# Bounded indirect loads of expert weights, and a new order for attention's rows, constants, splits and the MLP's beginning

## The edit

The indirect load of an extra block's weights gets a bound, so that rows of an expert number of 8 or more are out of range, and the number is no longer limited to 7. GpSimd's constants and its clearing of the values move into the phase before; the residual's scale, then the query rows and the key rows come ahead of its remainders. ScalarE places half of the keys' remainders and makes the values' high parts before it splits the first MLP unit, and VectorE makes that unit's up and down remainders between the maxima of the scores. TensorE makes half of the first up product inside attention's last steps, and the next unit's gate before the modulation is added. VectorE takes over the gate remainder of the second unit from GpSimd, and the modulation's rows and stack are written with fewer operations.

```diff
@@ -623,37 +623,54 @@
+    def products(self, pe, u, q, which, k, chunks=range(DC)):
+
+        g, n, p = self.g, self.tokens, buffer_of(self.items[u])
+        more = self.mod is not None and which == 0
+        to = g["bank"][:, 2 * (q % 2) + which, k * n:(k + 1) * n]
+        for d in chunks:
+            at = (which * DC + d) * UH + (q % self.groups + k) * P
+            for m, (w, a) in enumerate(((g["w_hi"], self.xT_hi), (g["w_hi"], self.xT_lo), (g["w_lo"], self.xT_hi))):
+                last = pe.matmul(to, w[p][:, at:at + P], a[:, d, :], start=d + m == 0 and (k == 0 or not more),
+                                 stop=d == DC - 1 and m == 2 and not more)
+        return last
+
+    def modulate(self, pe, u, q):
+
+        b_stack, m_stack = self.mod
+        n = self.tokens
+        for k in range(self.chunks):
+            at = u * UH + (q % self.groups + k) * P
+            last = pe.matmul(self.g["bank"][:, 2 * (q % 2), k * n:(k + 1) * n], b_stack[:, at:at + P], m_stack[:],
+                             start=False, stop=k == self.chunks - 1)
+        self.g_ps.mark(last)
+
+    def gate_ready(self, pe, u, q):
+        pe.wait_ge(self.g["gate_l"], self.items[u] + 1)
+        self.sil_r.wait(pe, q - 1)
+
+    def up_ready(self, pe, u, q):
+        pe.wait_ge(self.g["up_l"], self.items[u] + 1)
+        self.hid_r.wait(pe, q - 1)
+
+    def up_group(self, pe, u, q):
+        self.up_ready(pe, u, q)
+        for k in range(self.chunks):
+            last = self.products(pe, u, q, 1, k)
+        self.u_ps.mark(last)
+
     def gate_up_group(self, pe, u, q, between=None):
-        g, n, item = self.g, self.tokens, self.items[u]
...
+        self.gate_ready(pe, u, q)
+        for k in range(self.chunks):
+            last = self.products(pe, u, q, 0, k)
+        if self.mod is not None:
+            self.modulate(pe, u, q)
+        else:
+            self.g_ps.mark(last)
+        if between is not None:
+            between()
+        self.up_group(pe, u, q)
@@ -848,8 +865,7 @@
         step(dve.reduce_sum(self.expert[:], self.ahead[:], AX))
-        step(dve.tensor_scalar(self.expert[:], self.expert[:], float(E_ - 1), float(P), ALU.min, ALU.mult))
-        self.places_r.mark(dve.tensor_scalar(self.weights_at[:], self.expert[:], self.part[:, 0:1], None, ALU.add))
+        self.places_r.mark(dve.tensor_scalar(self.weights_at[:], self.expert[:], float(P), self.part[:, 0:1], ALU.mult, ALU.add))
@@ -907,7 +923,8 @@
             out=g["raw"][raw_of(u)][:], out_offset=None, in_=g["i"]["moe_w"].rearrange("u p w -> (u p) w"),
-            in_offset=bass.IndirectOffsetOnAxis(ap=self.routing.weights_at[:, b:b + 1], axis=0)).then_inc(raw_arrived(g, u)[0], 16)
+            in_offset=bass.IndirectOffsetOnAxis(ap=self.routing.weights_at[:, b:b + 1], axis=0),
+            bounds_check=E_ * P - 1, oob_is_err=False).then_inc(raw_arrived(g, u)[0], 16)
@@ -1635,10 +1652,12 @@
         root(1)
+        g["at_constants"](pool, step)
         norm(0)
...
         root(3)
+        g["at_clear"](pool, step)
         norm(2)
@@ -1734,6 +1753,8 @@
+UP_AHEAD = HEADS + LAG + PRODUCT + 1
+
@@ -1901,9 +1922,7 @@
-    def constants(pool):
-        step = linked(pool, g["pool_chain"])
-
+    def constants(pool, step):
         step(pool.memset(sel[:], 0.0))
@@ -1922,23 +1941,10 @@
+    g["at_clear"], g["at_constants"] = clear_values, constants
+
     def gpsimd(pool):
         step = linked(pool, g["pool_chain"])
-        clear_values(pool, step)
-        pool.wait_ge(ml["a_h"], 1)
-        pool.tensor_tensor(ml["A_split"][:, :, 1, :], att.A[:], ml["A_split"][:, :, 0, :].bitcast(F32), ALU.subtract)\
-            .then_inc(ml["a_l"], 1)
-        constants(pool)
-        att.value_weights_lo(pool)
-
-        pool.wait_ge(att.wqk_l, QK_PARTS)
-        pool.wait_ge(att.wu_p, 2)
-        pool.dma_start(K[KQ:KQ + SLOTS + 2].rearrange("p e n -> p (e n)"), i["key_rows"].bitcast(F32R)).then_inc(rows_in, 16)
-
-        pool.wait_ge(att.wu_l, 1)
-        gate_lo(pool, g, MLP_FIRST)
-        pool.wait_ge(q_p, GB)
-        pool.dma_start(Q[KQ:KQ + SLOTS].rearrange("p e n -> p (e n)"), i["query_rows"].bitcast(F32R)).then_inc(rows_in, 16)
@@ -1950,6 +1956,17 @@
         last.then_inc(ml["residual"], 1)
+        pool.wait_ge(q_p, GB)
+        pool.dma_start(Q[KQ:KQ + SLOTS].rearrange("p e n -> p (e n)"), i["query_rows"].bitcast(F32R)).then_inc(rows_in, 16)
+        pool.wait_ge(att.wqk_l, QK_PARTS)
+        pool.wait_ge(att.wu_p, 2)
+        pool.dma_start(K[KQ:KQ + SLOTS + 2].rearrange("p e n -> p (e n)"), i["key_rows"].bitcast(F32R)).then_inc(rows_in, 16)
+
+        att.value_weights_lo(pool)
+        pool.wait_ge(ml["a_h"], 1)
+        pool.tensor_tensor(ml["A_split"][:, :, 1, :], att.A[:], ml["A_split"][:, :, 0, :].bitcast(F32), ALU.subtract)\
+            .then_inc(ml["a_l"], 1)
+        gate_lo(pool, g, MLP_FIRST)
@@ -2117,6 +2134,10 @@
                 product(due(s, LAG + PRODUCT))
+            if s == UP_AHEAD:
+                pe.wait_ge(mx_r, SLOTS * HEADS)
+                g["ml_units"].up_ready(pe, 0, 0)
+                g["ml_units"].products(pe, 0, 0, 1, 0)
@@ -2151,13 +2172,11 @@
             keys_hi(1, o)
-        gate_up_hi(act, g, MLP_FIRST)
-        down_hi(act, g, MLP_FIRST)
+        act.wait_ge(k_l, 2 * GB)
+        for j in range(2):
+            place(act, K, 2, k_lo, j, k_in[j])
         act.wait_ge(ml["hat_p"], 1)
         act.activation(haT[:], bank[0:2 * RK, 5, 0:NO], ACT.Copy).then_inc(ml["hat_r"], 1)
-        act.wait_ge(k_l, 2 * GB)
-        for j in range(GH):
-            place(act, K, 2, k_lo, j, k_in[j])
         act.wait_ge(v_0, 1)
@@ -2169,6 +2188,10 @@
             values_hi(kt)
+        for j in range(2, GH):
+            place(act, K, 2, k_lo, j, k_in[j])
+        gate_up_hi(act, g, MLP_FIRST)
+        down_hi(act, g, MLP_FIRST)
@@ -2237,8 +2260,6 @@
             keys_lo(1, o)
-        up_lo(dve, g, MLP_FIRST)
-        down_lo(dve, g, MLP_FIRST)
@@ -2292,6 +2313,10 @@
                 maximum(s)
+            if s == 1:
+                up_lo(dve, g, MLP_FIRST)
+            if s == 2:
+                down_lo(dve, g, MLP_FIRST)
             if due(s, TURN_MAX, GB) is not None:
@@ -2333,7 +2358,7 @@
-    m_stack, m_hi = (g["over"]("ml_m_" + name, [96, NO], F32R, "xT_lo", k * NO) for k, name in enumerate(("stack", "hi")))
+    m_stack = g["over"]("ml_m_stack", [96, NO], F32R, "xT_lo")
@@ -2349,7 +2374,8 @@
     units = Units(sem, "ml", g, range(MLP_FIRST, MLP_FIRST + MLP_UNITS), OWN, (ml["xT_hi"], ml["xT_lo"]),
-                  lambda u, t: tg[:, 3:4], mod=(ml["b_stack"], m_stack, turn_modulation, modulation_ready), before=g["moe"])
+                  lambda u, t: tg[:, 3:4], mod=(ml["b_stack"], m_stack), before=g["moe"])
+    g["ml_units"] = units
@@ -2362,7 +2388,7 @@
     def gpsimd(pool):
-        for u in range(1, MLP_UNITS):
+        for u in range(2, MLP_UNITS):
             gate_lo(pool, g, MLP_FIRST + u)
@@ -2372,15 +2398,26 @@
         act.wait_ge(mt_p, 1)
-        act.activation(m_hi[:], bank[0:96, 6, 0:NO], ACT.Copy).then_inc(mh_r, 1)
+        act.activation(m_stack[:], bank[0:96, 6, 0:NO], ACT.Copy).then_inc(mh_r, 1)
         units.split_down(act, 1)
...
-        pe.wait_ge(g["at_max"], SLOTS * HEADS)
-        units.gate_up(pe, 0)
-        for u in range(MLP_UNITS):
+        units.u_ps.mark(units.products(pe, 0, 0, 1, 1))
+        units.gate_ready(pe, 0, 0)
+        units.products(pe, 0, 0, 0, 0)
+        turn_modulation(pe)
+        units.products(pe, 0, 0, 0, 1)
+        units.gate_ready(pe, 1, 1)
+        units.products(pe, 1, 1, 0, 0)
+        modulation_ready(pe)
+        units.modulate(pe, 0, 0)
+        units.products(pe, 1, 1, 0, 1)
+        units.modulate(pe, 1, 1)
+        units.up_group(pe, 1, 1)
+        units.down(pe, 0)
+        for u in range(1, MLP_UNITS):
             if u + 1 < MLP_UNITS:
@@ -2388,14 +2425,15 @@
+        gate_lo(dve, g, MLP_FIRST + 1)
         dve.wait_ge(th_r, 1)
-        step(dve.scalar_tensor_tensor(m_rows[:, :, 0, 0:RK], mod[:], MOD_SCALE, ml["ha"][:], ALU.mult, ALU.mult))
-        dve.tensor_copy(m_rows[:, :, 1, 0:RK], m_rows[:, :, 0, 0:RK])
-        dve.tensor_copy(m_rows[:, :, 2, 0:RK], m_rows[:, :, 0, 0:RK]).then_inc(m_r, 1)
+        for k in range(SLOTS):
+            last = dve.scalar_tensor_tensor(m_rows[:, k, :, 0:RK], mod[:, k].unsqueeze(1).broadcast_to([P, 3, RK]), MOD_SCALE,
+                                            ml["ha"][:, k].unsqueeze(1).broadcast_to([P, 3, RK]), ALU.mult, ALU.mult)
+        last.then_inc(m_r, 1)
         up_lo(dve, g, MLP_FIRST + 1)
         dve.wait_ge(mh_r, 1)
-        dve.tensor_copy(m_stack[0:64], m_hi[0:64].bitcast(F32))
-        dve.tensor_tensor(m_stack[64:96], bank[64:96, 6, 0:NO], m_hi[64:96].bitcast(F32), ALU.subtract)\
+        dve.tensor_tensor(m_stack[64:96], bank[64:96, 6, 0:NO], m_stack[64:96].bitcast(F32), ALU.subtract)\
            .then_inc(ms_r, 1)
```

(2 more changed lines are left out.)

## What the kernel has to compute

```python
def _L0_ffn_ref(hidden_states, router_w, w_gate, w_up, w_down, sw_gate, sw_up, sw_down):
    # x: (2048, 512), E = 8 experts, TOP_K = 2, H = 256; shared expert: 512
    probs = softmax(x @ router_w)
    topk_w, topk_idx = top_k(probs, TOP_K); topk_w = topk_w / sum(topk_w)
    y = (silu(x @ w_gate[e]) * (x @ w_up[e])) @ w_down[e]          # for each expert e
    return sum over the chosen e of topk_w * y + (silu(x @ sw_gate) * (x @ sw_up)) @ sw_down

def _L1_ffn_ref(hidden_states, ln1_w, ln2_w, Wq, Wk, Wv, Wo, A, B, W_in_base, W_up_base, W_down):
    # (4, 512, 512), 16 heads of 32, R = 16, F_ = 2048
    x = _rmsnorm(hidden_states, ln1_w)
    attn = _attention(x, Wq, Wk, Wv, Wo)                            # causal
    mod = MOD_SCALE * tanh(attn @ A)
    h = _rmsnorm(residual, ln2_w)
    gate = silu(h @ W_in_base.T + mod * (h @ A) @ B)
    up = h @ W_up_base.T
    return residual + (gate * up) @ W_down.T

x = x + tanh(g_xattn[0]) * _L0_xattn_ref(ctx_512, _layernorm(x), ...)
x = x + tanh(g_ffn[0]) * _L0_ffn_ref(_layernorm(x), ...)
x = x + tanh(g_xattn[1]) * _L1_xattn_ref(_layernorm(x), ctx_512, ...)
x = x + tanh(g_ffn[1]) * _L1_ffn_ref(_layernorm(x), ...)
```

## Baseline

| | us |
|---|---|
| time, median of 3 runs (lowest to highest) | 411.58 (409.77 to 411.79) |
| profiled execution, its own time | 409.13 |
| span of its slowest core (core 4) | 407.4 |
| spans of all cores | 400.0 to 407.4 |
| TensorE busy | 301.8 (74%) |
| VectorE busy | 295.3 (72%) |
| ScalarE busy | 221.4 (54%) |
| GpSimd busy | 139.3 (34%) |

### Profiler output for the unedited kernel

The page is one execution under the profiler, slowest core; times in us unless marked ns, Lnnn a source line. Parts: engine busy times, 40 slices in busy tenths (PEclk is TensorE's granted clock), DMA queues, the critical chain, the costliest instruction groups (busy, mean ns, idle before and its releaser), DMA issues.

```text
span 407.4 us, 5439 instructions; the slowest of 8 cores (400.0 to 407.4 us)
## 1 busy us (share of the span) xinstructions
PE 301.8 (74%) x1758; PEld 256.3 (63%) x1758; DVE 295.3 (72%) x653; ACT 221.4 (54%) x400; POOL 139.3 (34%) x302
## 2 busy tenths in 40 slices
PE   3500004589999888597968688975689989999996
PEld 1200004448887777476757566964579989999995
DVE  0799999738689999578844789565488865866654
ACT  2689996452746654464667255471057856455420
POOL 4377771432501354124212512566015021323300
PEclk9955555669999999899998699998589998999999
DMA  6799500171499999749975644369402076461001
GB/s 142 260 347 270 194 1 0 58 230 49 180 246 325 314 294 327 248 130 300 318 246 172 177 129 182 80 142 191 84 22 47 2 227 239 162 244 62 0 2 51
DMA packets 18796, 68.17 MB, mean 167 GB/s; under 512 B 3930, under 2 KB 4762, under 8 KB 15130
## 3 DMA queue, kind: packets, MB, share of 16 engines
q1 hardware_dynamic: 16224, 51.41, 41.3%
q0 software_dynamic: 2352, 15.37, 12.2%
q10 hardware_dynamic: 192, 1.05, 1.3%
HBM read 52.32 MB, written 10.75 MB: 155 GB/s over the span
## 4 chain that ended last, share of the span: by engine, by line
PE 51%; DVE 20%; DMA 15%; issue 5%; ACT 5%; POOL 2%; SPq 0%; ACTq 0%; POOLq 0%; DVEq 0%
PE bank L644 17%; DVE gr_junk L565 8%; PE bank L674 8%; DMA outputs_by_expert<-bl_out 4%; PE bank L965 3%; PE bank L2090 3%; PE bank L1969 3%; DMA at_w<-in_query_rows 3%; DMA unit_raw<-in_moe_w,ro_weights_at 3%; DMA at_raw<-in_WkT 3%; PE bank L1012 2%; DVE unit_lo L281 2%; PE bank L2048 2%; DMA at_raw<-in_Wv 2%; PE bank L442 2%
## 5 line engine op out<-in xcount | busy, mean ns | idle before, releaser
L281 DVE TENSOR_TENSOR unit_lo<-unit_raw,unit_hi 128x1024 fp32r<-128x1024 f32 x65 | 91.1, 1439 | 9.9 <-ACT unit_hi L272 4.8
L272 ACT ACTIVATE unit_hi<-unit_raw 128x1024 fp32r<-128x1024 f32 x50 | 50.1, 1055 | 6.1 <-DMA unit_raw<-in_moe_w,ro_weights_at 6.1
L281 POOL TENSOR_TENSOR unit_lo<-unit_raw,unit_hi 128x1024 fp32r<-128x1024 f32 x10 | 25.0, 2503 | 59.8 <-ACT unit_hi L272 59.7
L451 PE MATMUL bank<-ident,gr_sim 128*128 128x128 f32 x32 | 6.6, 400 | 50.2 <-DVE gr_sim L587 50.2
L451 PEld LDWEIGHTS bank<-ident,gr_sim 128*128 128x128 f32 x32 | 6.4, 312 | 51.0 <-issue 51.0
L478 ACT ACTIVATE gr_junk<-gr_sim,gr_mid 128x512 bf16<-128x512 f32 x48 | 34.6, 723 | 3.9 <-POOL gr_mid L520 0.9
L644 PE MATMUL bank<-ml_xT_hi,unit_hi 128*128 128x256 f32 x128 | 36.5, 285 | 0.0
L644 PE MATMUL bank<-ml_xT_hi,unit_lo 128*128 128x256 f32 x128 | 36.2, 283 | 0.0
L644 PE MATMUL bank<-ml_xT_lo,unit_hi 128*128 128x256 f32 x128 | 36.2, 283 | 0.0
L1031 POOL CAST unit_hi<-unit_raw 128x1024 fp32r<-128x1024 f32 x13 | 15.8, 1218 | 58.8 <-PE bank L1012 36.6
L1012 PE MATMUL bank<-unit_hi,bl_hT_hi 128*128 128x512 f32 x30 | 14.3, 478 | 17.4 <-DVE bl_hT_lo L999 17.4
(11 more groups left out here) (348 smaller groups left out, 961.3 us busy)
## 6 DMA issues: line engine op xcount, KB each, us to landing
unit_raw<-in_moe_w SPq DMA_DIRECT2D x10, 1536.0 KB, 12.6
unit_raw<-in_mlp_w SPq DMA_DIRECT2D x8, 1536.0 KB, 8.2
rows_by_expert<-bl_kept SPq DMA_DIRECT2D x1, 3840.0 KB, 28.9
bl_kept<-rows_by_expert SPq DMA_DIRECT2D x15, 256.0 KB, 8.2
outputs_by_expert<-bl_out SPq DMA_DIRECT2D x15, 256.0 KB, 5.5
at_K<-h_hi SPq DMA_DIRECT2D x8, 256.0 KB, 9.5
x<-in_x SPq DMA_DIRECT2D x4, 256.0 KB, 5.4
at_raw<-in_WqT SPq DMA_DIRECT2D x1, 1024.0 KB, 12.7
```

The lines of the kernel that those rows point to most:

```text
L272: act.activation(g["w_hi"][buffer_of(u)][:, part], raw[:, part], ACT.Copy).then_inc(ready, 1)
L281: return eng.tensor_tensor(g["w_lo"][buffer_of(u)][:, part], g["raw"][raw_of(u)][:, part], g["w_hi"][buffer_of(u)][:, part].bitcast(F32), ...
L451: last = pe.matmul(bank[:, t, q * P:(q + 1) * P], S[:, q, t * P:(t + 1) * P], ident[:], start=True, stop=True)
```

## A guess before measuring

The last expert blocks, attention's preparation and the MLP's beginning set the sum: -5, -4.6 and -1.4 us make -11 us, rounded up for a core with perhaps four empty blocks, to about 400 us, range 395 to 405.

## On the chip

Run time went down by 4.6%.

The kernel after took 396.29 us (median of four runs, 390.14 to 419.54) against 411.0 us (409.77 to 411.79) before, measured together. The ratio of the two kernels is 0.954, 95% interval 0.941 to 0.967, which is 392 us on a base of 411.0. A second measurement, on another base of 411.5 us, gave 0.953 (0.944 to 0.963).

The account below looks back on a forecast made before the run.

Parts of the forecast that it names:

- Attention's preparation: Before the first score matmul: query rows issued about 13 us earlier gain 7 us, less the splits' cost; -4.6 us.
- the next limit: After the query rows' wait, placement of the first heads' keys limits the first score, at about 282 us; 7 us gained.
- VectorE's two splits: Until now hidden, they move between the maxima that pace the scores, at 1.2 us each, 2.4 us in all.
- TensorE's wait of 2.76 us: In attention's preparation, TensorE's 2.76 us wait for the value weights' remainder was to go.
- Expert blocks: Last expert blocks: four extra blocks used, three late 1.5 MB loads go, block 12 stored about 5.6 us earlier; -5 us.
- MLP's beginning: Half of the first up product fills the wait for the last output copy, then TensorE is the limit; -1.4 us.
- The rival: Out-of-bound rows still fetched or stalling, keys holding scores as long, splits' 2.4 us on top: about 414 us; slower given 0.02.

## Looking back

### Why the prediction was right about the direction and wrong about the size

The main cause of the measured 19 us is two waits for DMA that went: the query rows, which now land before the first heads' keys, and the loads for expert blocks without rows. With the rows' DMAs put early and nothing else changed in the kernel before, it took 397.8 us against 406.7 (ratio 0.980), with only the bound on the indirect loads 403.8 (0.9935), and with both 392.5 (0.965), 14.2 us of the 19. Put into the kernel before, in either order, the rows give more than the bound.

- **Attention's preparation, predicted -4.6 us: the term that was mis-sized.** The mechanism was right: the first score waited for the query rows, then it waits for the keys. From the first projection matmul to the last product the mean over the cores fell from 81.2 us to 73.5, by 7.7 us. Up to the first score the gain was 9.9 us where 7 were forecast. The step that failed is the next limit, the placement of the first heads' keys, set at about 282 us, which is 32 us after the first projection matmul. In the trace before, the three DMAs of these keys had landed at 27.6 us by that count on core 4, so the limit was earlier than assumed even there; after, the first score comes 27.4 to 30.9 us after the first projection, 29.4 on the mean.
- **Against it stood +2.4 us for VectorE's two splits between the maxima of the scores.** The stretch from the first score to the last product grew by 2.2 us on the mean, which is near the forecast, in part by luck. A split took 1.22 us on six cores, as forecast, but 2.55 us for the first one on cores 0 and 6, beside a subtraction of GpSimd; on core 0, the slowest, both splits are in the chain. What the forecast didn't have is the clock: on core 0 TensorE waits 2.65 us for the maxima, and its clock is at half from 280.3 to 297.4 us. Taking the splits out doesn't cure it: with the two moved to a stretch where VectorE has idle time, the kernel took 393.7 us against 395.0, within the uncertainty, and two cores still took 47 us for that stretch, at half clock behind a wait of 4.19 us for the maxima's DMAs.
- **TensorE's wait of 2.76 us for the value weights' remainder went, as said, and gave nothing in the end.** The stage became 2.9 us shorter and the first score came 2.2 us sooner than with the early rows alone, but the first turned score (the scores that go to the exponentials, and need the maxima) comes 40.3 us behind the first projection with the early rows alone and 40.7 us with the whole change, because the splits delay the maxima by nearly as much. With the splits moved late it is still 40.2 us: then TensorE, partly at half clock, or the queue that issues the maxima's DMAs comes last.
- **The keys' placement is limited by the DMA engines too.** In the stretch from 270 to 282 us of core 0 after, the DMA share is 0.97 to 1.05, so issuing from another engine would hardly help by itself. The Trainium skill says in DMA: Bandwidth & Descriptors, section Issuing engines are not separate DMA queues, that DMAs started by different engines end on the same 16 DMA engines and interleave there. The trace agrees, as ScalarE's four placements and SyncE's eight share that full stretch.
- **Expert blocks, predicted -5 us, assuming four used extra blocks.** From block 7's store to block 14's the mean went from 40.9 to 36.8 us, 4.1 us, and between 2.8 and 7.0 us on every core. The term was read on core 4, where blocks 8 to 12 took 28.0 us; the mean of the cores was 27.1 us, and it fell to 22.8. Block 13 had followed block 12 by 4.7 us on the mean, probably because its work had piled up behind the late loads, and now follows by 5.0; the term forgot that. What was not foreseen is the spread: cores 2 to 5 use three extra blocks, not four, and skip a load in the crowd ahead of block 7 too; the other four keep it, and on core 0 a 256 KB store took 19.56 us there.
- **On that crowd** DMA: Bandwidth & Descriptors of the Trainium skill, section Queues, rings and completion order, says that a DMA engine goes round its queues packet by packet. The trace doesn't show single turns, but agrees in that the stores' queue moved 5.31 MB in the same 40 us as the 6.29 MB of indirect loads; the store paid 19.56 us against a median of 2.5 over all stores of that core.
- **MLP's beginning, predicted -1.4 us: 2.1 us measured as a mean.** On the two cores whose clock had stayed at 1.00 before, the gain was 1.4 and 1.5 us, the forecast. The term left out that the other six had a stretch at half clock there (core 0: 0.57 from 330 to 334 us), and that it goes with the filled gaps; they gained 1.9 to 3.6 us. No run separates the twelve matmuls in the gaps from the MLP's other new order.
- **The range.** The three terms, -11.0 us in the forecast, measure -13.9 us as means over the cores (-4.1, -7.7, -2.1), and the mean span fell by 15.5 us in the profiled executions. The time is that of the slowest core, though, and that is set by a spread the forecast had no term for: block 7 was stored between 168.8 and 180.1 us on the eight cores after.
- **The rival** that rows out of bounds are still fetched did not come about: core 0 moves 63.46 MB against 68.17, three blocks of 1.57 MB less, though the packets of GpSimd's queue are 2352 in both. Its other parts did come about, but smaller: the keys did become the limit, 9.9 us earlier than the rows had been, and the splits did come on top.

Open: why the two edits together gave more than their sum (0.965, interval 0.958 to 0.973, against a product of 0.974). The cores differ, which is part of it: the bound alone shortened the spans of cores 2 to 5 by 5.4 us and those of the other four by 2.0, over nine executions, and the slower four set the time. But the mean over all cores has some of it too (3.7 and 8.1 us alone, 13.6 together). Also open is whether the rest of the order has any worth in time beside the MLP's 2 us, and how much the bound is worth in the kernel after. Without the bound the kernel after was at 0.984 and the early rows alone at 0.980, intervals overlapping, so the rest gave nothing there; but then the bound accounts for 3% in the kernel after, where it gave 0.65% alone and 1.5% on top of the early rows. The last 5 us between 0.965 and 0.953, and that 3%, compare ratios of different chips.

### What to carry to other kernels

A DMA of 32 KB can hold a stage for long if it is issued among 3 MB of others (here it took 11.7 us to land); put small loads ahead of the large transfers that they would share the DMA engines with, and then look at what was waiting right behind them, since that is all that such a move can give (here 9.6 us, and no more with any other reordering). Work moved into a gap of an engine can be on the path of the next engine: the 2.2 us gained ahead of the scores went into two splits between their maxima. On several cores with data-dependent work, count the work of each core before giving one number for all. A wait removed ahead of a stage is worth nothing if the engine then waits inside it, and it can cost if the clock falls just before the dense part.

### What was not expected of the hardware

- **Idle time amid the scores cost more than the same idle time ahead of them.** In the kernel with the two splits moved late, core 0 had 3.59 us of idle time ahead of the scores; its clock was at half (0.50) from 269.4 to 276.3 us and full from 278 us on. Core 4 had 4.19 us behind the scores and was at half from 277.5 to 291.2 us. 0.50 of full is the lower of the two levels, 1.2 against 2.4 GHz. From the first value matmul to the last product core 4 needed 2.9 us more. In the kernel after, core 0 waited 2.65 us amid the scores and was at half from 280.3 to 297.4 us. It is no rule yet: core 7 of that kernel, with its idle time ahead of the scores, was at half from 271.5 to 274.9 us and again from 281.7 to 291.9 us. TensorE: Matmul & The Clock Gate of the Trainium skill, section HAM oscillation — how this bites in real kernels, tells of waits for DMA after which matmuls run at the lower clock; the trace agrees, and adds that the half clock may outlast the wait by 12 us while TensorE is busy.
- **Rows out of bounds cost packets but nearly no time.** On core 0 from 180 to 215 us GpSimd's queue had 432 packets with 0.00 MB and 0.6% of the DMA engines' time, where it had 418 with 4.55 MB and 43.2% before. The issue of such a load took 1.08 us on GpSimd, as before (1.10), and the first two landed 3.1 and 2.2 us after their issue, against 9.2 and 11.5 us before.
